# Weight sums in larger pieces, a third of them moved into attention, and batched transposes in the second FFN stage

**Profile.** How to read it: one execution, slowest core, us unless ns; L and a number is a source line. 1 busy time by engine, 2 the same in 40 slices (tenths; PEclk the granted TensorE clock), 3 DMA queues, 4 the chain that set the end, 5 groups by cost and what they waited for, 6 DMA issues and landing times.

```text
span 3155.5 us, 19981 instructions; the slowest of 8 cores (3112.8 to 3155.5 us)
## 1 busy us (share of the span) xinstructions
PE 1609.1 (51%) x6691; PEld 704.3 (22%) x6820; DVE 842.4 (27%) x1367; ACT 639.3 (20%) x747; POOL 36.7 (1%) x73
## 2 busy tenths in 40 slices
PE   0763555000000567754268788889892566555550
PEld 0321222000000233321223333333330222222220
DVE  0110000000000122225544444444451333333333
ACT  0222222222222555541500000000000000000025
POOL 1101000000000000000000000000000000000000
PEclk9976777555555799985689999988875767777775
DMA  9567555444444000021243333333324222222212
GB/s 191 149 165 176 157 166 155 147 146 146 143 143 143 23 1 1 1 68 40 98 142 120 108 119 120 120 110 117 113 88 142 72 72 72 72 73 75 72 32 106
DMA packets 65193, 331.51 MB, mean 105 GB/s; under 512 B 7238, under 2 KB 7494, under 8 KB 34758
## 3 DMA queue, kind: packets, MB, share of 16 engines
q1 hardware_dynamic: 55158, 305.05, 28.7%
q0 software_dynamic: 9936, 25.17, 5.3%
HBM read 338.58 MB, written 16.78 MB: 113 GB/s over the span
## 4 chain that ended last, share of the span: by engine, by line
DMA 52%; DVE 19%; ACT 14%; PE 8%; issue 5%; SPq 1%; DVEq 1%; ACTq 0%
DMA af<-w_sb 49%; ACT af L320 8%; DVE ab L648 6%; DVE ab L765 4%; DVE ab L645 3%; ACT ab L389 3%; DVE ab L762 2%; PE psR L357 2%; PE pH L685 2%; PE psO L364 1%; DVE ab L404 1%; DMA af<-xq 1%; DVE af L499 1%; PE psR L374 1%; DMA af<-x1spill 1%
## 5 line engine op out<-in xcount | busy, mean ns | idle before, releaser
L685 PE MATMUL pH<-ab 128*128 128x512 bf16 x2696 | 673.9, 413 | 128.7 <-DVE ab L657 89.9
L357 PE MATMUL psR<-ab 128*128 128x512 bf16 (+3 forms) x376 | 105.6, 337 | 578.4 <-DVE ab L404 576.5
L685 PEld LDWEIGHTS pH<-ab 128*128 128x128 bf16 x2752 | 283.5, 104 | 518.8 <-issue 338.3
L320 ACT ACTIVATE af<-af 128x2048 f32<-128x2048 f32 x134 | 247.3, 1845 | 740.1 <-DMA af<-w_sb 740.0
L802 PE MATMUL pH<-ab 128*128 128x512 bf16 x1347 | 342.1, 419 | 86.9 <-DVE ab L765 84.4
L404 DVE TENSOR_TENSOR ab<-ab 128x128 bf16<-128x128 bf16 x256 | 57.4, 224 | 742.5 <-ACT ab L389 741.5
L645 DVE TENSOR_SCALAR ab<-af 128x2048 bf16<-128x2048 f32 x86 | 110.6, 1286 | 409.3 <-DMA af<-w_sb 409.3
L802 PEld LDWEIGHTS pH<-ab 128*128 128x128 bf16 x1376 | 145.4, 106 | 278.8 <-issue 175.2
L648 DVE SCALAR_TENSOR_TENSOR ab<-af,ab 128x2048 bf16<-128x2048 f32 x86 | 202.3, 2352 | 9.4 <-DVE ab L645 0.5
L699 ACT ACTIVATE af<-pH,af 128x1024 f32<-128x1024 f32 x43 | 47.9, 1113 | 719.0 <-DVE ab L657 707.2
L762 DVE TENSOR_SCALAR ab<-af 128x688 bf16<-128x688 f32 x128 | 74.0, 578 | 416.6 <-DMA af<-w_sb 416.6
(11 more groups left out here) (90 smaller groups left out, 1079.0 us busy)
## 6 DMA issues: line engine op xcount, KB each, us to landing
af<-w_sb SPq DMA_DIRECT2D x204, 1024.0 KB, 5.0
af<-w_sb SPq DMA_DIRECT2D x128, 344.0 KB, 3.0
af<-w_sb SPq DMA_DIRECT2D x16, 704.0 KB, 4.0
ab<-xkvT POOLq DMA_DIRECT2D x32, 256.0 KB, 23.5
ab<-wq_sb POOLq DMA_DIRECT2D x16, 512.0 KB, 6.3
af<-xq SPq DMA_DIRECT2D x8, 1024.0 KB, 16.0
x1spill<-af SPq DMA_DIRECT2D x8, 1024.0 KB, 13.4
af<-x1spill SPq DMA_DIRECT2D x8, 1024.0 KB, 15.7
```

The lines of the kernel that those rows point to most:

```text
L320: INC(scalar.activation(buf, buf, AF.Abs, accum_out=aff(F_PAR + i, 1)), "fS", 1)
L357: tensor.matmul(psR[:, b2 * 512:b2 * 512 + n2], ones128, abf(A_PT + OFF[kc] + b2 * 512, n2), start=(kc == 0), stop=stop)
L685: last = tensor.matmul(ps[:, b2 * 512:(b2 + 1) * 512], lhs, abf(A_XKV + ec * 1024 + b2 * 512, 512), start=(ec == 0), stop=(ec == NEC - 1))
```

**Starting point.**

| what | value |
|---|---|
| median of 3 runs | 3144.57 us (3142.71 to 3153.9) |
| profiled execution, span of the slowest core | 3155.5 us (cores 3112.8 to 3155.5 us) |
| TensorE busy | 1609.1 us, 51% |
| VectorE busy | 842.4 us, 27% |
| ScalarE busy | 639.3 us, 20% |
| DMA share of the chain that ended last | 52% |

**Reference program.**

```python
def _L0_attn_ref(x, Wq, bq, Wk, bk, Wv, bv):
    q = jnp.einsum('bse,hed->bhsd', x, Wq) + bq[None, :, None, :]
    kg = jnp.einsum('bse,ged->bgsd', x, Wk) + bk[None, :, None, :]
    vg = jnp.einsum('bse,ged->bgsd', x, Wv) + bv[None, :, None, :]
    ...
    scores = jnp.einsum('bhqd,bhkd->bhqk', q, k) * (1.0 / np.sqrt(d))
    scores = jnp.where(causal[None, None, :, :], -jnp.inf, scores)
    out = jnp.einsum('bhqk,bhkd->bhqd', jax.nn.softmax(scores, axis=-1), v)
    ...

def ternary_quant(w):
    s = jnp.mean(jnp.abs(w))
    q = jnp.clip(jnp.round(w / s), -1.0, 1.0) * s
    return w + jax.lax.stop_gradient(q - w)

def _L0_ffn_ref(x, w1, w3, w2):
    w1q, w3q, w2q = ternary_quant(w1), ternary_quant(w3), ternary_quant(w2)
    h1 = jnp.einsum('bsd,hd->bsh', x, w1q)
    h3 = jnp.einsum('bsd,hd->bsh', x, w3q)
    return jnp.einsum('bsh,dh->bsd', _silu(h1) * h3, w2q)

# x is [4, 2048, 2048] f32; w1, w3 are [5461, 2048], w2 is [2048, 5461], f32
x = _layernorm(x + _L0_attn_ref(x, Wq, bq, Wk, bk, Wv, bv))
x = _layernorm(x + _L0_ffn_ref(x, w1, w3, w2))
```

**Modification.** Three parts. The sums run over larger pieces: three chunks of w1 or w3 in one load of 3 MB, or one whole chunk of w2 (5504 columns), through two buffers in place of four, with 46 pieces in place of 134. The 30 pieces of w1 and w3 stay ahead of attention; the 16 of w2 go into ScalarE's program inside attention, one after the exponential of chunk 7 of each head. In the second FFN stage the eight transposes of an output chunk go into one PSUM tile, two in turn, with one semaphore step for four transposes and one for eight additions.

```diff
--- before.py
+++ after.py
@@ -58,8 +58,8 @@
 F_RC = 304
 F_X1 = 432
 F_ABS = 432
-F_RSB = 10672
-F_PAR = 12720
+F_RSB = 12720
+F_PAR = 14768
 F_W1S = 432
 F_W3S = 4528
 F_SIL = 8624
@@ -294,33 +294,51 @@
         NUNITS = unit[0]
 
         abs_pieces = []
-        for hc in range(NHC):
-            abs_pieces.append(("w1", hc, 0, 2048))
-        for hc in range(NHC):
-            abs_pieces.append(("w3", hc, 0, 2048))
+        for w in ("w1", "w3"):
+            c0 = 0
+            while c0 < NHC:
+                nch = min(3, NHC - c0)
+                abs_pieces.append((w, c0, nch))
+                c0 += nch
         for ec in range(NEC):
-            abs_pieces += [("w2", ec, 0, 2048), ("w2", ec, 2048, 2048),
-                           ("w2", ec, 4096, 1408)]
+            abs_pieces.append(("w2", ec, 1))
         NABS = len(abs_pieces)
+        NW1P = (NHC + 2) // 3
+
+        def _abs_cols(p):
+            return 5504 if p[0] == "w2" else p[2] * 2048
+
+        def _abs_src(p):
+            w, c0, nch = p
+            if w == "w2":
+                return d_w2[c0]
+            t = (d_w1 if w == "w1" else d_w3).tensor
+            return bass.AP(t, c0 * 128 * 2048,
+                           [[2048, 128], [128 * 2048, nch], [1, 2048]])
 
         def p_abs_sync(sync):
             W(sync, "ld", LD_CONSTS)
-            for i, (w, c, o, n) in enumerate(abs_pieces):
-                if i >= 4:
-                    W(sync, "fS", i - 3)
-                src = {"w1": d_w1, "w3": d_w3, "w2": d_w2}[w]
-                INC(sync.dma_start(out=aff(F_ABS + (i % 4) * 2048, n),
-                                   in_=src[c][:, o:o + n]), "ld", 16)
+            for i, p in enumerate(abs_pieces):
+                if i >= 2:
+                    W(sync, "fS", i - 1)
+                INC(sync.dma_start(out=aff(F_ABS + (i % 2) * 6144, _abs_cols(p)),
+                                   in_=_abs_src(p)), "ld", 16)
         on("sync", p_abs_sync)
 
-        def p_abs_scalar(scalar):
-            for i, (w, c, o, n) in enumerate(abs_pieces):
-                W(scalar, "ld", LD_CONSTS + 16 * min(i + 4, NABS))
-                buf = aff(F_ABS + (i % 4) * 2048, n)
+        NPRE = 2 * NW1P
+
+        def emit_abs_scalar(i):
+            p = abs_pieces[i]
+            def sfun(scalar, i=i, p=p):
+                W(scalar, "ld", LD_CONSTS + 16 * min(i + 2, NABS))
+                buf = aff(F_ABS + (i % 2) * 6144, _abs_cols(p))
                 INC(scalar.activation(buf, buf, AF.Abs,
                                       accum_out=aff(F_PAR + i, 1)), "fS", 1)
-        on("scalar", p_abs_scalar)
-        FS_ABS = cnt["fS"]
+            on("scalar", sfun)
+
+        for i in range(NPRE):
+            emit_abs_scalar(i)
+        FS_PRE = cnt["fS"]
 
         def p_att_tensor(tensor):
             W(tensor, "pe", NUNITS)
@@ -378,8 +396,8 @@
         on("tensor", p_att_tensor)
         FT_ATT = cnt["fT"]
 
-        def p_att_scalar(scalar):
-            for idx in range(256):
+        def p_att_scalar_idx(idx):
+            def sfun(scalar, idx=idx):
                 h, kc = divmod(idx, 16)
                 N = NV[kc] * 128
                 ps = psA if kc % 2 == 0 else psB
@@ -392,7 +410,14 @@
                     W(scalar, "av", idx + 1)
                     INC(scalar.activation(abf(A_XKV + h * 1024, 1024), psO[:],
                                           AF.Copy), "oev", 1)
-        on("scalar", p_att_scalar)
+            on("scalar", sfun)
+
+        for idx in range(256):
+            p_att_scalar_idx(idx)
+            h, kc = divmod(idx, 16)
+            if kc == 7 and NPRE + h < NABS:
+                emit_abs_scalar(NPRE + h)
+        FS_ABS = cnt["fS"]
 
         def p_att_vector(vector):
             W(vector, "lc", LC_CONSTS)
@@ -418,9 +443,9 @@
 
         def p_fin_vector(vector):
             W(vector, "fS", FS_ABS)
-            vector.reduce_sum(aff(F_P3 + 0, 1), aff(F_PAR + 0, 43), AX.X)
-            vector.reduce_sum(aff(F_P3 + 1, 1), aff(F_PAR + 43, 43), AX.X)
-            INC(vector.reduce_sum(aff(F_P3 + 2, 1), aff(F_PAR + 86, 48), AX.X),
+            vector.reduce_sum(aff(F_P3 + 0, 1), aff(F_PAR + 0, NW1P), AX.X)
+            vector.reduce_sum(aff(F_P3 + 1, 1), aff(F_PAR + NW1P, NW1P), AX.X)
+            INC(vector.reduce_sum(aff(F_P3 + 2, 1), aff(F_PAR + 2 * NW1P, NEC), AX.X),
                 "fV", 1)
         on("vector", p_fin_vector)
         FV_P3 = cnt["fV"]
@@ -770,15 +795,14 @@
             def vfun(vector, ec=ec):
                 if ec == 0:
                     W(vector, "lc", LC_X1R)
-                for half in range(2):
-                    for t4 in range(4):
-                        gi = (ec * 2 + half) * 4 + t4
-                        t = half * 4 + t4
-                        W(vector, "bt", gi + 1)
-                        slot = pH[2 + gi % 2][:, ((gi // 2) % 2) * 512:
-                                              ((gi // 2) % 2) * 512 + 128]
-                        x1s = aff(F_X1 + t * 2048 + ec * 128, 128)
-                        INC(vector.tensor_tensor(x1s, slot, x1s, ALU.add), "bs", 1)
+                pT = pH[2 + ec % 2]
+                W(vector, "bt", 2 * ec + 2)
+                last = None
+                for t in range(8):
+                    x1s = aff(F_X1 + t * 2048 + ec * 128, 128)
+                    last = vector.tensor_tensor(x1s, pT[:, t * 128:(t + 1) * 128],
+                                                x1s, ALU.add)
+                INC(last, "bs", 1)
             on("vector", vfun)
 
         for ec in range(NEC):
@@ -806,17 +830,19 @@
                     INC(last, "bm", 1)
                 if ec >= 1:
                     jc = ec - 1
+                    pT = pH[2 + jc % 2]
+                    if jc >= 2:
+                        W(tensor, "bs", jc - 1)
                     for half in range(2):
                         hh = jc * 2 + half
                         W(tensor, "be", hh + 1)
+                        last_t = None
                         for t4 in range(4):
-                            gi = hh * 4 + t4
-                            if gi >= 4:
-                                W(tensor, "bs", gi - 3)
-                            slot = pH[2 + gi % 2][:, ((gi // 2) % 2) * 512:
-                                                  ((gi // 2) % 2) * 512 + 128]
-                            INC(tensor.transpose(slot, aff(F_FSC + t4 * 128, 128),
-                                                 identf), "bt", 1)
+                            t = half * 4 + t4
+                            last_t = tensor.transpose(
+                                pT[:, t * 128:(t + 1) * 128],
+                                aff(F_FSC + t4 * 128, 128), identf)
+                        INC(last_t, "bt", 1)
         on("tensor", p_fb_tensor)
 
         def p_fb_scalar(scalar):
@@ -824,9 +850,11 @@
                 par = ec % 2
                 W(scalar, "bm", ec + 1)
                 for half in range(2):
-                    hh = ec * 2 + half
-                    if hh >= 1:
-                        W(scalar, "bt", hh * 4)
+                    if half == 0:
+                        if ec >= 1:
+                            W(scalar, "bt", 2 * ec)
+                    else:
+                        W(scalar, "bt", 2 * ec + 1)
                     INC(scalar.activation(aff(F_FSC, 512),
                                           pH[par][:, half * 512:(half + 1) * 512],
                                           AF.Copy, scale=aff(F_NS + 2, 1)), "be", 1)
@@ -835,7 +863,7 @@
         emit_fb_stt(NEC - 2)
         emit_fb_stt(NEC - 1)
         def p_fb_vdone(vector):
-            W(vector, "bs", 128)
+            W(vector, "bs", NEC)
             INC(vector.tensor_copy(aff(F_LN + 0, 1), aff(F_ONC, 1)), "fV", 1)
         on("vector", p_fb_vdone)
         FV_FB = cnt["fV"]
```

**Outcome.** The edit saved 2.7% of the run time.

| | before | after |
|---|---|---|
| median | 3146.0 us (8 runs) | 3060.97 us (3056.75 to 3066.08, 8 runs) |
| ratio | | 0.9727, 95% interval 0.9711 to 0.9743 |
| profiled execution, slowest core | 3155.5 us | 3058.5 us |
| start of the first exponential | 1045.9 us | 631.9 us |
| first to last exponential (starts) | 347.8 us | 671.5 us |

The change makes the kernel 2.7% faster, by 85 us. Attention starts 414 us sooner, 31 us short of the 445 us forecast, but then takes 324 us longer.

The account below looks back on a forecast made before the run. Attention was taken to wait for ScalarE's sums, alternating with their loads. From 3145 us: 445 off for its earlier start, 112 added for in-head sums, 10 for the clock, 5 off for batching, about 2817; predicted 2815 us, range 2755 to 2885.

Parts of the forecast that it names:

- the case that no tables are switched in the heads: In attention's heads: if the tables stay put, with no reloads around the w2 sums, the kernel takes about 2775 us.
- Earlier start of attention: Ahead of attention: with 30 larger pieces the last sum ends near 600 us, so attention starts some 445 us sooner.
- Time of a piece: Sums ahead of attention: three megabytes load in an estimated 10.8 us, the sum takes 5.4 us; 16.6 us a piece.
- The in-head sums: Inside attention: sixteen w2 sums of 4.9 + 0.2 us; with table loads 7.7 us each, about 7 exposed, 112 us.
- The step that failed: ScalarE in attention: switching between sum and exponential suggests two table loads of 1.28 us more per head.
- TensorE's clock: In attention: the clock may fall during the stalls from in-head sums; 10 us allowed.
- The second FFN stage: VectorE's additions there already run back to back and then wait for the load; batching them gives perhaps 5 us.
- The strongest rival: Three-megabyte loads starve the projections' loads, attention starts at 1044 us, in-head sums cost 112 us: 3250 us; slower given 0.02.

**Why the prediction was too low by 246 us.**

The main cause of the measured outcome is a side effect of how the change is written. To place a sum inside each head it hands each exponential and each sum to ScalarE's program as a function, or block, of its own, and every block with an activation gets a table load of 1.283 us: 302 of them for the sums and exponentials. With the same activations in the same order in one block there is one, and the kernel takes 2777.05 us in place of 3060.97. So the change without the split was worth 363 us (ratio 0.8851, 0.882 to 0.8882), and the split with its table loads took 284 us of it back.

The rule of one load for each block is shown from three sides. The kernel before, with nothing but the split of its 256 exponentials, had 256 loads and took 3371.21 us in place of 3140.07. With eight exponentials to a block the count fell to 78 and the time to 2865.71 us. And in one block no load stood between a sum and an exponential. The Trainium skill says it in "ScalarE activation tables: per-element evaluation and per-set limits", section "Table sets in the compiler and the runtime": "The back end places the table loads per block". The traces agree: the kernel before has 52 blocks with an activation and 52 loads, and the changed kernel, with 302 in place of two of them, has 352 blocks and 352 loads.

The prediction also gave a sum for the case that no tables are switched in the heads, about 2775 us, and the kernel with one block took 2777.05. That is a check of its other terms, with small errors that cancel in part: there attention began 456 us sooner and not 445, it was 86 us longer where about 80 were forecast with the clock's allowance, and the second FFN stage gave nothing in place of 5 us.

Point by point:

- Earlier start of attention: right. The prediction put the first exponential about 445 us sooner, near 600 us; it came 414 us sooner, at 631.9 us. The 30 sums ahead of it had a table load each, 38 us, which stood on the path since weight load, table load and sum alternate. With everything in one block the first exponential came at 589.7 us.
- Time of a piece: partly off. The prediction had 10.8 us for a load of 3 MB, by a line through the times of smaller loads, and 16.6 us for a piece, where its own terms (10.8, 5.4 and 0.2) add up to 16.4; the median in the changed kernel was 12.6 us and 12.0 in the single block. Over 28 such pieces that is 34 to 50 us, and the prediction had set 50 us apart for loads that compete with the projections, which covered this.
- The in-head sums: right in kind. The prediction had 7.7 us of work, of which 7 exposed, 112 us in all. Without the table loads the sum is 5.0 us and costs 5.2 us, 84 us in all, with what TensorE's lower clock adds.
- The step that failed: the prediction took two table loads more for each head, one into the sum's table and one back. It read the load of 1.28 us between the last sum and the first exponential of the kernel before as a switch from one function's table to the other's. It was the first activation of a new block. One table holds both: in the single block one load served all 46 sums and all 256 exponentials. The Trainium skill has Abs among the cheap functions that fill every set ("ScalarE: Activation LUTs", section "Table sets: the hidden batching unit"), and the trace agrees for the one set that it shows. So the kernel got 17 loads in a head and not 2, 349 us in all: ScalarE was busy for 629 of attention's 670 us, and attention ran at its pace.
- TensorE's clock: the prediction allowed 10 us for a fall. It fell from 0.93 to 0.69 in attention, as a mean between the two levels of 2.4 and 1.2 GHz, and to 0.72 in the kernel before with only the split, so the split alone brings it down. With ScalarE idle for only 41 of the 670 us, a faster TensorE could win back those 41 us there at most.
- The second FFN stage: nearly right. The prediction gave it perhaps 5 us, and it gained nothing. The batched additions took 1.67 us in place of 1.92, and VectorE then waited 1.78 us for the load in place of 1.67. From first to last product the stage took 601.7 us before and 603.1 after.
- The strongest rival, that larger loads starve the projections and gain nothing, did not happen, though the projections did become slower. The last Q projection began its last products at 598.6 us in place of 533.5, but that is still ahead of the last sum before attention, which began at 628.5 us. The larger pieces alone, with all sums ahead of attention in one block and the batched additions in place, gave 226 us.

The diff and the trace before could have told it: the diff replaces one function with a loop over 256 by 256 functions, and all 52 table loads of the trace before stood at the head of a block, 48 of them in the layer norms, whose 48 short functions had one each. There a load of 1.28 us stood between the square that ends one function (1490.34 us) and the scaled copy and square of the next (1491.65 us), and the prediction makes no use of these rows.

**What to carry to other kernels.**

When a change cuts an engine's program into many blocks to place work between its instructions, count the blocks that contain an activation and add a table load of 1.28 us of ScalarE's time for each (0.9 to 1.2 us of the kernel's time in these runs, where ScalarE set the pace); one function that holds both kinds of instructions gives the same order with one load. Work moved into a stage where none of it hides can still pay, if each piece costs more where it was: a w2 sum cost 13.6 us alternating with its load ahead of attention ((807.1 - 589.7) / 16) and 5.2 us inside it. A stage whose wait is for a load gains nothing from shorter work between loads: with VectorE's eight additions 0.25 us shorter, the second FFN stage took 603.1 us in place of 601.7.

**What was not expected of the hardware.**

A table load costs its 1.283 us even when the table wanted is the one in place, and in the timeline nothing beside it: the activation began 0.01 us after its end (load at 985.84 for 1.28, activation at 987.13). The loads of 3,072 KB took 11.9 to 12.6 us (medians of the kernels with larger pieces), most of them while Q's weights were loaded too, and those of 2,752 KB took 9.1 to 9.6 us, with no load of Q's weights beside them.
